# Four-layer bidirectional WKV block: the first stage's scans, clamps, loads and PE sums in another order

**Profile.** The page is one execution under the profiler, slowest core; times in us unless marked ns, Lnnn a source line. Parts: engine busy times, 40 slices in busy tenths (PEclk is TensorE's granted clock), DMA queues, the critical chain, the costliest instruction groups (busy, mean ns, idle before and its releaser), DMA issues.

```text
span 59.1 us, 994 instructions; the slowest of 8 cores (58.0 to 59.1 us)
## 1 busy us (share of the span) xinstructions
PE 48.1 (81%) x321; PEld 41.0 (69%) x322; DVE 47.3 (80%) x129; ACT 36.3 (61%) x71; POOL 22.2 (38%) x43
## 2 busy tenths in 40 slices
PE   2999999999999999999555637999992769990920
PEld 2999999979897588778425211999991648970800
DVE  1085996698999999897596988999999898999620
ACT  0861939487145929989708988999998583440000
POOL 4575815402978795405177530042058000000000
PEclk9999999999999999999995555555999999999999
DMA  0699999999999999999889998983000000000002
GB/s 0 186 114 245 255 270 321 343 268 314 367 324 324 306 346 306 181 217 136 240 305 300 333 322 316 305 366 139 11 0 0 0 0 0 0 0 0 0 0 89
DMA packets 2984, 11.15 MB, mean 189 GB/s; under 512 B 476, under 2 KB 1164, under 8 KB 2212
## 3 DMA queue, kind: packets, MB, share of 16 engines
q1 hardware_dynamic: 2692, 10.92, 62.1%
q10 hardware_dynamic: 288, 0.19, 2.0%
HBM read 10.97 MB, written 0.13 MB: 188 GB/s over the span
## 4 chain that ended last, share of the span: by engine, by line
DVE 31%; DMA 25%; PE 11%; ACT 11%; SPq 10%; issue 6%; POOL 1%; DVEq 0%
DMA raw<-in_l_w 25%; PE ps L1114 3%; DVE st L633 3%; SPq L282 2%; DVE hid L815 2%; DVE hid L820 2%; DVE bn L808 2%; SPq L287 2%; DVE z_t L800 2%; DVE act L867 2%; ACT L510 2%; SPq L279 2%; DVE wg L648 2%; ACT w_abs_out L439 2%; PE ps L927 2%
## 5 line engine op out<-in xcount | busy, mean ns | idle before, releaser
L901 PE MATMUL ps<-ones 128*128 128x128 f32 x70 | 12.7, 341 | 2.0 <-DVE ones L657 1.0
L901 PEld LDWEIGHTS ps<-ones 128*128 128x128 f32 x70 | 11.5, 248 | 2.4 <-ACT t_tok L522 1.2
L594 DVE TENSOR_TENSOR_SCAN back<-row,ps 128x255 f32<-128x255 f32 x16 | 10.2, 665 | 0.0
L347 POOL TENSOR_SCALAR raw<-raw,w_inv 128x1024 f32<-128x1024 f32 (+1 forms) x5 | 5.1, 1034 | 10.9 <-DVE w_inv L617 7.7
L943 PE MATMUL ps<-y,up_w 128*128 128x128 f32 (+1 forms) x52 | 7.1, 285 | 0.0
L963 PE MATMUL ps<-dn_w,h 128*128 128x256 f32 (+1 forms) x26 | 6.5, 394 | 0.0
L943 PEld LDWEIGHTS ps<-y,up_w 128*128 128x128 f32 (+1 forms) x52 | 6.1, 186 | 0.5 <-issue 0.2
L439 ACT ACTIVATE w_abs_out<-raw 128x1024 bf16<-128x1024 f32 (+1 forms) x5 | 4.8, 964 | 1.6 <-DMA raw<-in_l_w 1.2
L590 DVE TENSOR_TENSOR_SCAN mix<-ps,row 128x128 f32<-128x128 f32 x16 | 5.7, 402 | 0.0
L963 PEld LDWEIGHTS ps<-dn_w,h 128*128 128x128 f32 (+1 forms) x26 | 4.6, 189 | 1.2 <-issue 0.7
L320 POOL TENSOR_SCALAR bonus<-bonus 128x256 f32<-128x256 f32 x3 | 2.5, 846 | 5.2 <-DVE comb L722 3.3
(11 more groups left out here) (174 smaller groups left out, 110.3 us busy)
## 6 DMA issues: line engine op xcount, KB each, us to landing
raw<-in_l_w SPq DMA_DIRECT2D x2, 1024.0 KB, 15.9
gate_raw<-in_w_gate SPq DMA_DIRECT2D x2, 1024.0 KB, 26.7
rows<-in_rows_in SPq DMA_DIRECT2D x1, 1024.0 KB, 23.1
lin_raw<-in_w_lin SPq DMA_DIRECT2D x1, 1024.0 KB, 30.6
up_w<-in_w_up SPq DMA_DIRECT2D x1, 688.0 KB, 7.3
dn_w<-in_w_dn SPq DMA_DIRECT2D x1, 640.0 KB, 9.8
up_w<-in_w_up SPq DMA_DIRECT2D x1, 512.0 KB, 8.1
dn_w<-in_w_dn SPq DMA_DIRECT2D x1, 512.0 KB, 10.6
```

The lines of the kernel that those rows point to most:

```text
L347: nc.gpsimd.tensor_scalar(raw[i][:, part], raw[i][:, part], w_inv[:, i:i + 1], ROUND, ALU.mult, ALU.add).then_inc(w_round, 1)
L594: return nc.vector.tensor_tensor_scan(back[:, BACK_OF[l], c, k, 0:T - 1][:, ::-1], row[:, c, k, 1:T][:, ::-1], decay(l, c, T - 1), 0.0, AL ...
L901: nc.tensor.matmul(ps[:, bank, 0:P], ones[:], ones[:], start=True, stop=True)
```

**Old kernel.**

| What | us |
|---|---|
| time, median of 3 runs | 61.02 |
| profiled execution, its own time | 61.22 |
| its span, slowest core (core 4) | 59.1 |
| spans of the eight cores | 58.0 to 59.1 |
| PE busy | 48.1 (81%) |
| DVE busy | 47.3 (80%) |
| ACT busy | 36.3 (61%) |
| POOL busy | 22.2 (38%) |

**Task.**

```python
decay = exp(-exp(w)) * (0.5 + 0.5 * tf)          # tf = sigmoid(sum(time_emb))
ek  = exp(minimum(k, 30));  ekv = ek * v          # k and v are the same input
nf, df = forward scans of (ekv, ek) with decay;  nb, db = the same scans in reverse
euk = exp(minimum(u + k, 30))
num = nf + nb - ekv + euk * v;  den = df + db - ek + euk
cond = sigmoid(r) * num / maximum(den, 1e-8) * (0.8 + 0.2 * tf)
...
x = x + L0_ffn(L0_cond(x, k, k))    # mixture of 8 experts, top 2, and a shared one
x = x + L1_ffn(L1_cond(x, k, k))    # rms norm, ternary weights
x = x + L2_ffn(L2_cond(x, k, k))    # two ternary layers, gelu, layer norm
x = x + L3_ffn(L3_cond(x, k, k))    # fp8, gated
```

**Patch.** The clamp of the later keys goes from DVE to POOL, with a second bound, and the layer 0 bonus is made by ACT from the keys with a bias and then clamped by POOL. DVE runs both pairs of forward scans before the first back scans. POOL scales `wide_gamma` later. x is loaded on the queue of the keys, third in order. PE adds the forward terms of both sums, and x, before the bonus. Two smaller moves: `floor` is computed behind `y0`, and ACT's second sum of absolute weights stands behind the layer 1 reciprocal and the table load.

```diff
@@ sync
             sp.dma_start(k_rest[:], k_rest_in).then_inc(ld_rest, 16)
+            sp.dma_start(x_ch[:], x_in).then_inc(ld_x, 16)
@@ gpsimd
+            def cap_rest():
+                pool.wait_ge(ld_rest, 16)
+                nc.gpsimd.tensor_scalar(k_min_rest[:], k_rest[:], LIMIT, LOWEST, ALU.min, ALU.max).then_inc(k_min_r, 1)
...
             def cap_bonus(l):
-                pool.wait_ge(bonus_exp, 1 + CH * l)
-                nc.gpsimd.tensor_scalar(bonus[:, l, :, 0], bonus[:, l, :, 0], CEILING, None, ALU.min).then_inc(
+                pool.wait_ge(bonus_exp, CH * (l + 1))
+                nc.gpsimd.tensor_scalar(bonus[:, l, :, 0], bonus[:, l, :, 0], CEILING, 0.0, ALU.min,
+                                        ALU.max).then_inc(
                     bonus_cap, 1)
...
-            pool.wait_ge(ld_heads, 16)
-            for c in range(CH):
-                nc.gpsimd.tensor_scalar(wide_gamma[:, c], idf, gamma[:, c:c + 1], None, ALU.mult).then_inc(gamma_done, 1)
             row_kv(0, k_own[:])
+            cap_rest()
+            cap_bonus(0)
             row_kv(1, k_rest[:])
             bonus_kv(0)
+            pool.wait_ge(ld_heads, 16)
+            for c in range(CH):
+                nc.gpsimd.tensor_scalar(wide_gamma[:, c], idf, gamma[:, c:c + 1], None, ALU.mult).then_inc(gamma_done, 1)
             cap_bonus(1)
@@ scalar
-            nc.scalar.dma_start(x_ch[:], x_in).then_inc(ld_x, 16)
             tables_of(LN_EXP)
             act_e.wait_ge(ld_heads, 16)
-            link(nc.scalar.activation(dec0[:, 0], wu[:, 0], ACT.Exp))
+            nc.scalar.activation(dec0[:, 0], wu[:, 0], ACT.Exp).then_inc(act_step, 1)
+            act_e.wait_ge(cond_sum, 1)
+            nc.scalar.activation(tf[:, 1:2], tf[:, 0:1], ACT.Exp, scale=-1.0).then_inc(exps, 1)
...
             act_e.wait_ge(memset_done, 1)
             nc.scalar.activation(dec0[:, 1], dec0[:, 0], ACT.Exp, scale=-1.0, bias=half[:, 3:4]).then_inc(exps, 1)
-            act_e.wait_ge(cond_sum, 1)
-            nc.scalar.activation(tf[:, 1:2], tf[:, 0:1], ACT.Exp, scale=-1.0).then_inc(exps, 1)
             act_e.wait_ge(k_min, 1)
             nc.scalar.activation(row[:, :, 0, 0:TOK], k_min_own[:], ACT.Exp).then_inc(ek_ready, 1)
-            act_e.wait_ge(k_min, 2)
+            bonus_of(0)
+            act_e.wait_ge(k_min_r, 1)
             nc.scalar.activation(row[:, :, 0, TOK:], k_min_rest[:], ACT.Exp).then_inc(ek_ready, 1)
-            act_e.wait_ge(shifted, CH)
-            nc.scalar.activation(bonus[:, 0, :, 0], bonus[:, 0, :, 0], ACT.Exp).then_inc(bonus_exp, 1)
...
             tables_of(LN_EXP)
-            weights_abs(1)
             act_e.wait_ge(den_sum, 2)
             recip(mix[:, 1:3, :, 0], mix[:, 1:3, :, 0])
             tables_of(GELU)
+            weights_abs(1)
@@ vector
-            shift(0, 0)
-            shift(0, 1)
-            dve.wait_ge(exps, 2)
+            dve.wait_ge(exps, 1)
             link(nc.vector.tensor_scalar(tf[:, 2:3], tf[:, 1:2], 1.0, None, ALU.add))
             link(nc.vector.reciprocal(tf[:, 3:4], tf[:, 2:3]))
+            dve.wait_ge(exps, 2)
...
-            dve.wait_ge(ld_rest, 16)
-            nc.vector.tensor_scalar(k_min_rest[:], k_rest[:], LIMIT, None, ALU.min).then_inc(k_min, 1)
             dve.wait_ge(decays, 1)
             dve.wait_ge(ek_ready, 1)
             scan_forward(0, 0)
             nc.vector.tensor_scalar(out_half, tf[:, 3:4], 0.1, 0.4, ALU.mult, ALU.add).then_inc(out_scale, 1)
-            dve.wait_ge(ek_ready, 2)
-            for c in range(CH):
-                back_of(0, c, 0).then_inc(back0_done, 1)
             dve.wait_ge(kv_ready, 1)
             scan_forward(0, 1)
+            dve.wait_ge(ek_ready, 2)
+            for c in range(CH):
+                back_of(0, c, 0).then_inc(back0_done, 1)
             dve.wait_ge(kv_ready, 2)
             back_of(0, 0, 1).then_inc(back0_done, 1)
...
@@ tensor
+            def keep_x(c):
+                pe.wait_ge(ld_x, 16)
+                nc.tensor.matmul(down_ps, xT[:, c * TOK:(c + 1) * TOK], ...)
...
             for c in range(CH):
                 pe.wait_ge(forward, c + 1)
                 nc.tensor.matmul(den0_ps[:, c], idf, mix[:, 0, c, 0], start=True, stop=False)
-            pe.wait_ge(bonus_exp, 1)
+            for c in range(CH):
+                pe.wait_ge(forward, CH + c + 1)
+                nc.tensor.matmul(num0_ps[:, c], idf, mix[:, 0, c, 1], start=True, stop=False)
+            for c in range(CH):
+                keep_x(c)
+            pe.wait_ge(bonus_cap, 1)
             for c in range(CH):
                 nc.tensor.matmul(den0_ps[:, c], idf, bonus[:, 0, c, 0], start=False, stop=False)
             for c in range(CH):
                 pe.wait_ge(back0_done, c + 1)
                 mm = nc.tensor.matmul(den0_ps[:, c], idf, back[:, 0, c, 0, 0:TOK], start=False, stop=True)
             mm.then_inc(den0, 1)
-            pe.wait_ge(ld_x, 16)
-            for c in range(CH):
-                nc.tensor.matmul(down_ps, xT[:, c * TOK:(c + 1) * TOK], ...)
             pe.wait_ge(bonus_v, 1)
             for c in range(CH):
-                nc.tensor.matmul(num0_ps[:, c], idf, bonus[:, 0, c, 1], start=True, stop=False)
-            for c in range(CH):
-                pe.wait_ge(forward, CH + c + 1)
-                nc.tensor.matmul(num0_ps[:, c], idf, mix[:, 0, c, 1], start=False, stop=False)
+                nc.tensor.matmul(num0_ps[:, c], idf, bonus[:, 0, c, 1], start=False, stop=False)
```

More of the change, by code:

```diff
@@ L62 @@
 E8MAX = 240.0
+LOWEST = -3.0e38
 QMAX = 127.0
@@ L227, in build @@
         cond_sum, exps, decays, out_scale = (sem(n) for n in ("cond_sum", "exps", "decays", "out_scale"))
[L228 to L231, removed]
+        k_min, k_min_r, ek_ready, kv_ready, ones_set, memset_done = (
+            sem(n) for n in ("k_min", "k_min_r", "ek_ready", "kv_ready", "ones_set", "memset_done"))
+        bonus_exp, bonus_cap, bonus_v, back0_done, den0, den0_log, den0_cap, recip0, num0 = (
+            sem(n) for n in ("bonus_exp", "bonus_cap", "bonus_v", "back0_done", "den0", "den0_log",
                              "den0_cap", "recip0", "num0"))
@@ L318, in cap_bonus @@
             def cap_bonus(l):
-                pool.wait_ge(bonus_exp, 1 + CH * l)
-                nc.gpsimd.tensor_scalar(bonus[:, l, :, 0], bonus[:, l, :, 0], CEILING, None, ALU.min).then_inc(
+                pool.wait_ge(bonus_exp, CH * (l + 1))
+                nc.gpsimd.tensor_scalar(bonus[:, l, :, 0], bonus[:, l, :, 0], CEILING, 0.0, ALU.min,
+                                        ALU.max).then_inc(
                     bonus_cap, 1)
             def bonus_kv(l):
[L324 to L327, removed]
+                pool.wait_ge(bonus_cap, l + 1)
                 nc.gpsimd.tensor_tensor(bonus[:, l, :, 1], bonus[:, l, :, 0], k_own[:], ALU.mult).then_inc(bonus_v, 1)
             def add_bonus(l, k, scans):
-                pool.wait_ge(bonus_cap, l)
+                pool.wait_ge(forward, scans)
                 if k:
                     pool.wait_ge(bonus_v, l + 1)
-                pool.wait_ge(forward, scans)
+                else:
+                    pool.wait_ge(bonus_cap, l + 1)
                 nc.gpsimd.tensor_tensor(mix[:, l, :, k], mix[:, l, :, k], bonus[:, l, :, k], ALU.add).then_inc(
@@ L367, in _ @@
             nc.gpsimd.memset(hid[:, HID:HID + 1], (HID * L2_EPS) ** 0.5).then_inc(memset_done, 1)
+            row_kv(0, k_own[:])
+            cap_rest()
+            cap_bonus(0)
+            row_kv(1, k_rest[:])
+            bonus_kv(0)
             pool.wait_ge(ld_heads, 16)
@@ L370, in _ @@
                 nc.gpsimd.tensor_scalar(wide_gamma[:, c], idf, gamma[:, c:c + 1], None, ALU.mult).then_inc(gamma_done, 1)
-            row_kv(0, k_own[:])
-            row_kv(1, k_rest[:])
-            bonus_kv(0)
             cap_bonus(1)
@@ L462, in _ @@
             nc.scalar.dma_start(heads[:], heads_in).then_inc(ld_heads, 16)
-            nc.scalar.dma_start(x_ch[:], x_in).then_inc(ld_x, 16)
             tables_of(LN_EXP)
             act_e.wait_ge(ld_heads, 16)
-            link(nc.scalar.activation(dec0[:, 0], wu[:, 0], ACT.Exp))
+            nc.scalar.activation(dec0[:, 0], wu[:, 0], ACT.Exp).then_inc(act_step, 1)
+            act_e.wait_ge(cond_sum, 1)
+            nc.scalar.activation(tf[:, 1:2], tf[:, 0:1], ACT.Exp, scale=-1.0).then_inc(exps, 1)
+            n_step[0] += 1
+            act_e.wait_ge(act_step, n_step[0])
             act_e.wait_ge(memset_done, 1)
             nc.scalar.activation(dec0[:, 1], dec0[:, 0], ACT.Exp, scale=-1.0, bias=half[:, 3:4]).then_inc(exps, 1)
-            act_e.wait_ge(cond_sum, 1)
-            nc.scalar.activation(tf[:, 1:2], tf[:, 0:1], ACT.Exp, scale=-1.0).then_inc(exps, 1)
             act_e.wait_ge(k_min, 1)
             nc.scalar.activation(row[:, :, 0, 0:TOK], k_min_own[:], ACT.Exp).then_inc(ek_ready, 1)
-            act_e.wait_ge(k_min, 2)
+            bonus_of(0)
+            act_e.wait_ge(k_min_r, 1)
```

(38 more changed lines are left out.)

**Effect.** The kernel now needs 0.97% more time.

| | before | after |
|---|---|---|
| time, median | 60.95 us (4 runs, 60.82 to 61.09) | 61.59 us (4 runs, 61.44 to 62.62) |
| ratio after / before | | 1.0097, 95% interval 1.005 to 1.0143 |
| span of the slowest core | 59.1 us (core 4) | 59.6 us (core 6) |
| latest start of the logarithm of `den0` | 8.38 us (core 6) | 9.56 us (core 6) |
| latest end of `y0` on any core | 11.03 us | 11.85 us |

What follows compares the result with a forecast made beforehand. It took DVE's serial chain ahead of y0, then PE up to layer 1's first tanh, to bound the kernel: 61.02 - 0.8 = 60.2 us, range 59.7 to 60.8.

Steps and rivals of the forecast that it cites:

- DVE's scans come early: On DVE ahead of y0: wait, clamp and two bonus shifts removed; both forward pairs run from about 4.5 to 6.1 us.
- PE has the forward terms and x added before the back terms come, where it was about 0.4 us behind; by this y0 comes 0.8 to 0.9 us earlier: On PE ahead of y0: forward terms and x are done before the back terms come; y0 0.8 to 0.9 us earlier.
- the back scans hardly earlier: On DVE ahead of y0: the back scans start at about 6.1 us, where they ran from 6.21 before.
- ACT no longer holds the tanh: At layer 1's first tanh: the moved sum of weights removes ACT's hold of 0.4 us on core 4; PE remains.
- The last down weights: Before layer 1's first tanh: if these (landed at about 23.0) hold PE, about 0.7 us of its gain is left.
- Behind it the order is unchanged: After layer 1's first tanh: same order as before, so the 0.8 us gained reaches the end.
- The way to a slower time that was named: POOL's clamps 0.85 us each in series, weights landing 0.4 us later, moved sum before tanh: about 61.4 us; slower 0.08.

**Why the prediction was wrong.**

The forecast was 60.2 us, 0.8 us faster; the kernel took 61.59 us, ratio 1.0097 (1.005 to 1.0143). The main cause is the new order of the sums on PE: it puts 8 instructions, four for the forward terms of the numerator and four for x, 1.3 us together at the fast pace (0.45 and 0.86 in the chain of waits), ahead of the back terms that finish the denominator. With that order alone put back, the kernel took 61.04 us, ratio 0.9995 (0.9964 to 1.0027): all of the loss is gone. In the profiled executions the order costs 0.64 us up to the last DVE instruction (57.09 against 56.45 us at the latest). The rest of the change gains 0.5 us there (56.95 before) and loses 0.35 us behind the output, where the program's end took 0.74 us instead of 0.39; what in the change makes this last part stays open, and the prediction had no term for it.

- **"DVE's scans come early": right.** The first forward pair was forecast for about 4.5 us and ran at 4.37, the second was done at 5.79, and the back scans started at 5.96 (forecast 6.1). The new clamp of the later keys on GpSimd took 0.40 us, where 0.5 was estimated and 0.85 feared.
- **"PE has the forward terms and x added before the back terms come, where it was about 0.4 us behind; by this y0 comes 0.8 to 0.9 us earlier": wrong, and this is the step that failed.** It took the early inputs for early products. PE was not free to take them. On the slowest core its 24 filler instructions (products of a matrix of ones that only keep it busy), at 220 ns each, start at 1.04 us and last to 6.3, long after the first scans are ready (4.7 and 5.1), and from there on it has no gap. So every instruction put ahead of the denominator's back terms delays them by its full length: the logarithm of the denominator started at 9.56 us instead of 8.38 on core 6, though the back scans it adds last had been ready since 7.2. Even on core 4, whose fillers ended soonest (5.35), x's load landed at 6.40, PE was through with x only at about 7.4, and the logarithm started at 8.50. From the other side: the kernel before with x's four instructions alone moved ahead took 61.29 us, ratio 1.0044 (1.0009 to 1.0078).
- **What the early scans were worth with the old order.** `y0` was done at 10.49 to 10.78 us, no earlier than before as a whole (9.91 to 11.03), and the kernel took 61.04 us. The prediction itself had the back scans hardly earlier, and they set `y0` there: on seven of eight cores it ended 3.3 us after the second of them, as x and the whole numerator still stand behind the denominator on PE. Where PE had idle time, it was ahead of the denominator's back terms (0.24 us on core 5).
- **Why the new order did not merely leave the time the same.** PE's work ahead of `y0` is the same in both orders, 54 instructions. But the last back scan stands behind the denominator's logarithm in DVE's program. With the denominator late, DVE stood still for 2.17 us with that scan at hand, and PE then for 0.61 us waiting for it. The latest `y0` ended at 11.85 us instead of 11.03, and the first tanh on core 6 came at 26.14 us instead of 25.37. With that scan moved ahead, the kernel took 61.45 us (1.0074): by these times this wait is the smaller part, the late denominator itself the larger. The Trainium skill, "Perfetto Trace Analysis", section "Per-engine timelines", has DVE, ACT and GPSIMD as strict FIFOs; by that rule a ready scan behind `den_log` waits with it, and the trace agrees with its 2.17 us.
- **"ACT no longer holds the tanh": right.** The second sum of weights, moved behind the table load, let the tanh follow PE within 0.04 us on all cores, where core 4 had waited 0.43 us. The last down weights held nothing back here. This is why the slowest core lost only 0.4 us at the first tanh (25.74 to 26.14). On the slowest core of the kernel with PE's order put back the weights, landed at 23.40 us, did hold PE, by 0.5 us, as the prediction had allowed for.
- **"Behind it the order is unchanged": true of the order, not of the times.** On core 6 the delay of 0.77 us at the first tanh was 0.51 us at the last DVE instruction (56.58 to 57.09). In the kernel before, PE's granted clock was 0.50 (the level of 1.2 GHz) from 32 us on, in the changed one it was still 1.00 (2.4 GHz) up to 34 us, and the transposes of layer 2 took 0.44 us instead of 0.69. In both kernels the stretch from the first tanh to the last DVE instruction took 30.95 to 30.98 us on the cores with a mean granted clock of 0.94, and 31.21 to 31.23 us on the others. In the changed kernel its three latest cores were those with 0.94, which made up 0.25 us; why these, is not shown, and nothing in the prediction stood for it. These are the rows (window, us, PE busy, granted clock, DMA share, GB/s), of before and then of after:

```profile
33.00:34.00 1.00, 0.69 (x2) 0.50 0.93 279
```

```profile
33.00:34.00 1.00, 0.21 (x2) 1.00 1.07 311
```

- **The way to a slower time that was named** (clamps of 0.85 us each on GpSimd, weights landing later, the sum of weights in front of the tanh) was not the one that came: the clamps took 0.40 us, and with the load and the moved sum still in place the kernel was back at 61.04 us. The load did cost something where x stood ahead: x landed at up to 7.34 us, and with the last back scan moved ahead PE stood still for it for 0.82 us on one core.

**What to carry to other kernels.**

Before you pull work forward on one engine, look at whether the engine that consumes it has any gap there, fillers included: a product whose input comes earlier starts no earlier if the queue is full, and what is put in front of the value on which the next engine waits costs its full length. Ask also which input comes last: here the back scans did, and they had not moved. Order such a queue by who waits for the result (here the denominator, which feeds ACT and DVE), and let terms that nobody waits for, like x, go last. And do not let a ready instruction stand behind a wait for another engine, as the last back scan did for 2.17 us. And compare two kernels behind their last instruction of work too: 0.35 us were lost there.

**What the runs showed of the hardware.**

- **PE's pace changes at another time on each core.** The same fillers, begun at 1.04 us, ended between 5.35 us (core 4) and 6.53 us (core 6) in one execution of the changed kernel, as an instruction takes 220 ns at first and 111 ns later, a ratio of 1.98. The granted clock reads 1.00 throughout that stretch, so here only the lengths show the slow pace (24 instructions from 1.04 to 6.33 us, four from 7.16 to 7.60). The Trainium skill, "TensorE: Matmul & The Clock Gate", section "Part 1: The HAM clock gate", has a half-rate state of 1.2 GHz by default that activity lifts to 2.4 GHz; the ratio of the two lengths agrees with it.
- **Fillers bought more than they cost in the kernel before.** Three filler products fewer left PE idle for 1.27 us on one core, which then ran slow until 10.2 us instead of about 7; the kernel took 62.34 us, ratio 1.0179. On four other cores `y0` came early, at 9.85 to 10.16 us, and on three of these PE then waited for the last down weights, so the idle time is not the whole of the loss. In the changed kernel, where the scans come early, the same cut took the ratio to the kernel before from 1.0097 to 1.0046.
- **A clamp on GpSimd was faster with a second operation.** On 128x256 f32 the form with one operation took 0.846 us, the form with minimum and maximum 0.400 us (mean of four).
- **x landed later on the keys' queue.** From its issue it took 4.1 to 5.7 us over the cores, where it had taken 3.0 to 4.5 us on ACT's queue, and it was issued 0.48 us later (1.63 against 1.15).
- **The end of the program differs in length between kernels.** From the landing of the output to the end of the span it took 0.38 to 0.39 us on all cores of the three kernels built on the one before, and 0.73 to 0.75 us on all cores of the five built on the changed one. No run here shows why.
